# LayerNorm sums of the attention stage on ScalarE, its residual add on GpSimd, and another order of TensorE's work

## The chip, the cores and the metric

The kernel runs on one core of one Trainium2 chip. The metric is device time in microseconds (us), the median of three runs. A core has five instruction queues that run side by side and meet only through semaphores: TensorE (PE; its weight loads are shown as PEld), VectorE (DVE), ScalarE (ACT), GpSimd (POOL) and SyncE (SP), which here only starts DMAs.

## The reference

The input x is 32 sequences of 256 tokens with 128 features, 8192 tokens in all. Three steps follow each other, each on the LayerNorm of the running x, each with a residual add:

```
x = x + 0.5 * ffn(layernorm(x))
x = x + attn(layernorm(x))
x = x + 0.5 * ffn(layernorm(x))

ffn(x)  = gelu(x @ bw1.T + b1) @ bw2.T + b2      # hidden 512; bw = sign(w) * mean|w| of the row
attn(x): q, k, v = x @ q_w.T, x @ k_w.T, x @ v_w.T, cut into 16 heads of E = 8
         lc  = sigmoid(tanh(x @ cs_w1.T + cs_b1) @ cs_w2.T + cs_b2)      # 32 hidden, 16 heads
         lam = clip(sigmoid(decay) * (1 + 0.2 * lc), 0, 0.9995)
         state[e, f] = state[e, f] * lam[e] + k[e] * v[f]      # scan over the 256 tokens
         y[f] = sum over e of q[e] * state[e, f];  result y @ o_w.T
layernorm(x) = (x - mean) / sqrt(var + 1e-5), over the 128 features
```

## The kernel before

Tokens are handled in 8 blocks (NB) of 1024, a block being 4 sequences or 8 tiles (TILES) of 128 tokens. x stays on the chip in `x_res` with tokens on the partitions. There are three stages, FFN, attention, FFN, and each loops over the 8 blocks. All that is matrix work runs with features on the partitions and 1024 tokens in the free dimension, so that each block is normalised in token form (`xn`), transposed by TensorE (`turn_in`, eight 128x128 transposes, L666), worked on, and its result `yT` transposed back (`turn_out`) and added to `x_res`.

PSUM holds four things of 1024 columns: `turn` (one buffer, which the transposes and all projections share in a fixed order, one after the other: each is filled by TensorE and must be drained before the next), `work` (two buffers) and `acc`.

The attention stage of block n is a loop over f, the 8 components of v. In each step f:
- TensorE's `spread_v` (L794) writes v's component f, repeated over e, into `work[f % 2]`. It may do so once the scan of step f-2 has read that buffer.
- VectorE multiplies it with `kT` (L633) and runs the scan along the tokens (L645) into `state[f % 4]`.
- GpSimd multiplies the state with `qT` into `qS[f]` (L283). The scan of step f waits for the product of step f-4.
Behind this, in the same steps f, the engines prepare block n+1 and finish block n-1. TensorE: the transposes of block n+1 in at f=0; then one projection per step through `turn` in the order of ATTN_ORDER (c1, v, c2, v_lo, k, q at f=1 to 6); the head sums over e (`sum_heads`, L807) of the first four products at f=6 and of the last four at f=2 of the next block, the output projection (`out_proj`, L815) at f=3 of the next block, and `turn_out` of that result at f=7. ScalarE drains each of these: `keep_xT` (L356), c1 with a tanh (L457), v (L453), c2 with a tanh and a scaling (L462, L465), v_lo (L455), k (L449), q (L445), `keep_heads` (L366), `result_attn` (L361). v and v_lo are the two parts of v in a reduced format; SyncE moves them by DMA into `xT_hi` and `xT_lo` (L208).

The statistics of LayerNorm for the block that the normalisation is two blocks ahead of (at the end of the stage, those of the second FFN) are VectorE's: in attention `bn_stats` of four tiles at f=0 and four at f=1 (L536, between the product and the scan), and `bn_aggr` of all eight at f=2 (L546). GpSimd makes the inverse deviation and the shift of them (`inverse_std`, four small instructions, L242 to L251, at f=4), and ScalarE normalises the eight tiles at f=6 (`normalise`, L389). The residual add `add_result` (L570), x_res + turn, is VectorE's as well, after the scan of f=6.

The order in which `turn` is used sets much of this: `ATTN_ORDER = ["in", "c1", "v", "c2", "v_lo", "k", "q", "out"]`. For the first block of attention the projections are made in the tail of the first FFN, in the order v, v_lo, c1, c2, k, q (`FIRST_TAIL`). In the FFN stages TensorE computes `hidden` (L711, L712) and `down` (L726, L727, L730), ScalarE the gelu (L403), and VectorE and ScalarE split the gelu into two parts (L414, L582, L590).

Of the kernel before, what the change touches and what calls it, by code (L numbers as in the profile page):

```python
# [7 lines left out]
ALU = mybir.AluOpType  # L8
# [9 lines left out]
def macaron(nc, x, q_w, k_w, v_w, o_w, cs_w1, cs_b1, cs_w2, cs_b2, decay, w1, b1, w2, b2, out):  # L18
# [3 lines left out]
    HID = w1.shape[0]  # L22
    TOKENS = SEQS * T
# [3 lines left out]
    NJ = HID // P  # L27
    assert D == P and HEADS * E == P and BLK % T == 0 and NB % 2 == 0 and NB >= 4 and NJ % 2 == 0 and E % 4 == 0
# [16 lines left out]
    ATTN_ORDER = ["in", "c1", "v", "c2", "v_lo", "k", "q", "out"]  # L45
# [19 lines left out]
    with ExitStack() as ctx:  # L65
# [16 lines left out]
        rstd = sb("rstd", [P, 2, TILES])  # L82
        minus_half = sb("minus_half", [P, TILES])
# [10 lines left out]
        c1 = sb("c1", [DH, BLK])[:]  # L94
# [25 lines left out]
        cs_w2_sb = sb("cs_w2_sb", [P, DH])  # L120
        v_wT = sb("v_wT", [P, P])
        cs_w1T = sb("cs_w1T", [P, DH])
        cs_w2T = sb("cs_w2T", [DH, P])
        cs_b1_sb = sb("cs_b1_sb", [DH, 1])
# [22 lines left out]
        stats_done = sem("stats_done")  # L147
        var_eps_done = sem("var_eps_done")
# [25 lines left out]
        o_w_done = sem("o_w_done")  # L174
        proj_done = sem("proj_done")
# [53 lines left out]
        def _(pool):  # L229
# [7 lines left out]
            def inverse_std(g, par):  # L237

                if not (isinstance(g, int) and g < 3):
                    pool.wait_ge(xn_act_done, g - 2)  # L240
                pool.wait_ge(stats_done, g + 1)
                nc.gpsimd.tensor_scalar(var_eps[:, par, :], mean_var[:, par, :, 1], EPS, None, ALU.add  # L242
                                        ).then_inc(var_eps_done, 1)
# [4 lines left out]
                nc.gpsimd.tensor_tensor(neg_mean_rstd[:, par, :], mean_var[:, par, :, 0], rstd[:, par, :],  # L248
                                        ALU.mult).then_inc(mean_rstd_done, 1)
                pool.wait_ge(mean_rstd_done, g + 1)  # L250
                nc.gpsimd.tensor_scalar(neg_mean_rstd[:, par, :], neg_mean_rstd[:, par, :], -1.0, None, ALU.mult  # L251
                                        ).then_inc(shift_done, 1)
# [8 lines left out]

            inverse_std(0, 0)
# [618 lines left out]
```

## Time and profile before

| | |
|---|---|
| median of 3 runs | 456.82 us (455.24 to 457.25) |
| the profiled execution, its own time | 456.72 us |
| its span, from the first to the last instruction | 454.9 us |
| first FFN, up to the first product of attention | 115.5 us |
| attention, first product to the end of the last scan | 249.7 us |
| second FFN | 89.8 us |
| VectorE busy | 408.2 us, 90% of the span |
| TensorE busy | 384.0 us, 84% |
| ScalarE busy | 267.4 us, 59% |
| GpSimd busy | 242.7 us, 53% |

Spans and starts are counted from the first instruction. A busy share is an average over three stages with different limits, so the attention stage is looked at by itself. "Granted clock" (PEclk) is the share of TensorE's full clock of 2.4 GHz that was granted; its two levels are 2.4 and 1.2 GHz, so that 0.94 is a mean over stretches of both.

### The profile page before, as it was taken

What the parts mean: (1) busy time and instruction counts of PE and PEld (TensorE: products, weight loads), DVE (VectorE), ACT (ScalarE), POOL (GpSimd) and SP (SyncE); (2) the same over time, 40 slices, a digit from 0 to 9 for tenths busy, and PEclk for the clock granted to TensorE, in tenths of its full rate; (3) what the DMA queues carried; (4) which work ended last, traced back from release to release, by engine and by line L of the source; (5) the groups of instructions that cost most, each with busy time, mean ns of one, the idle gap of its engine ahead of it and who ended that gap; (6) DMA issues with size and microseconds to landing.
All of it is one profiled execution on the core that took longest, in us unless ns stands there. A gap on an engine that the chain in (4) does not pass through costs nothing.

```text
span 454.9 us, 4783 instructions
## 1 busy us (share of the span) xinstructions
PE 384.0 (84%) x1535; PEld 212.6 (47%) x1535; DVE 408.2 (90%) x729; ACT 267.4 (59%) x341; POOL 242.7 (53%) x183
## 2 busy tenths in 40 slices
PE   0899999988886987986987879869844689999996
PEld 0667777753333233332332332333311247777774
DVE  5999999950898999999999999999999989999863
ACT  2699999975335244453542543535501459999983
POOL 3254333341377587686695785866956863333300
PEclk9999999999969798898998998989978789999999
DMA  9700000021030120110110301101100000112213
GB/s 240 202 1 1 1 1 0 1 58 34 1 71 25 30 62 1 46 46 0 48 46 1 92 2 46 46 2 47 46 2 0 0 0 1 47 46 78 62 48 92
DMA packets 21168, 17.90 MB, mean 39 GB/s; under 512 B 1524, under 2 KB 18968, under 8 KB 21144
## 3 DMA queue, kind: packets, MB, share of 16 engines
q1 hardware_dynamic: 19216, 16.78, 13.9%
q10 hardware_dynamic: 1928, 0.82, 0.7%
q8 instruction: 12, 0.20, 0.2%
q14 instruction: 12, 0.10, 0.1%
HBM read 5.02 MB, written 4.19 MB: 20 GB/s over the span
## 4 chain that ended last, share of the span: by engine, by line
PE 48%; DVE 44%; ACT 5%; issue 1%; DMA 1%; POOL 1%; DVEq 0%; ACTq 0%; POOLq 0%
DVE state L645 23%; DVE work L633 11%; PE turn L784 8%; PE turn L666 6%; PE work L711 6%; PE work L712 6%; PE acc L730 5%; PE acc L726 4%; PE acc L727 4%; DVE bn L536 3%; DVE x_res L570 3%; PE acc L807 2%; PE work L794 2%; PE turn L776 2%; PE acc L815 1%; DVE gelu_lo L590 1%
## 5 line engine op out<-in xcount | busy, mean ns | idle before, releaser
L283 POOL TENSOR_TENSOR qS<-qT,state 128x1024 f32<-128x1024 f32 x64 | 151.1, 2365 | 74.2 <-DVE state L645 74.2
L645 DVE TENSOR_TENSOR_SCAN state<-lam,work 128x1024 f32<-128x1024 f32 x64 | 145.8, 2278 | 4.4 <-DVE work L633 0.5
L633 DVE TENSOR_TENSOR work<-work,kT 128x1024 f32<-128x1024 f32 x64 | 77.4, 1210 | 12.3 <-PE work L794 12.3
L403 ACT ACTIVATE state<-work,b_sb,alpha 128x1024 f32<-128x1024 f32 x64 | 77.3, 1208 | 14.8 <-PE work L712 14.2
L242 POOL TENSOR_SCALAR var_eps<-mean_var 128x8 f32<-128x8 f32 x24 | 25.0, 1042 | 86.2 <-DVE mean_var L546 85.4
L590 DVE TENSOR_TENSOR gelu_lo<-state,gelu_hi 128x1024 fp32r<-128x1024 f32 x48 | 58.3, 1216 | 9.0 <-ACT gelu_hi L414 8.9
L711 PE MATMUL work<-xT_hi,sign1T 128*128 128x512 f32 x128 | 59.9, 468 | 5.6 <-DVE state L645 4.1
L712 PE MATMUL work<-xT_lo,sign1T 128*128 128x512 f32 x128 | 51.7, 404 | 0.0
L794 PE MATMUL work<-xT_hi,pick_v 128*128 128x512 f32 x64 | 26.6, 501 | 24.6 <-DVE state L645 24.4
L389 ACT ACTIVATE xn<-x_res,neg_mean_rstd,rstd 128x128 f32<-128x128 f32 x92 | 37.8, 488 | 8.9 <-POOL neg_mean_rstd L251 8.9
L536 DVE BATCH_NORM_STATS2 bn<-x_res 128x6 f32<-128x128 f32 x192 | 40.0, 278 | 2.8 <-DMA x_res<-in_L_attn_x 2.8
L245 POOL TENSOR_TENSOR rstd<-var_eps,minus_half 128x8 f32<-128x8 f32 x24 | 41.4, 1726 | 2.0
L726 PE MATMUL acc<-gelu_hi,sign2T 128*128 128x512 f32 x96 | 39.5, 412 | 0.4 <-ACT yT L361 0.3
L784 PE MATMUL turn<-xT,projT 128*128 128x512 f32 x64 | 31.6, 617 | 9.3 <-ACT kT L449 4.9
L727 PE MATMUL acc<-gelu_lo,sign2T 128*128 128x512 f32 x96 | 38.0, 396 | 0.0
L414 ACT CAST gelu_hi<-state 128x1024 fp32r<-128x1024 f32 x32 | 33.6, 1050 | 0.6
L807 PE MATMUL acc<-qS,head_sel 128*32 128x512 f32 x256 | 33.8, 650 | 0.0
L794 PE MATMUL work<-xT_lo,pick_v 128*128 128x512 f32 x64 | 26.9, 503 | 7.6 <-DVE state L645 7.5
L794 PEld LDWEIGHTS work<-xT_hi,pick_v 128*128 128x128 f32 x64 | 11.4, 221 | 46.3 <-DVE state L645 41.2
L570 DVE TENSOR_TENSOR x_res<-x_res,turn 128x1024 f32<-128x1024 f32 x23 | 27.9, 1211 | 5.6 <-PE turn L666 5.6
L711 PEld LDWEIGHTS work<-xT_hi,sign1T 128*128 128x128 f32 x128 | 24.9, 194 | 16.2 <-issue 5.2
L457 ACT ACTIVATE c<-turn,cs_b_sb 32x1024 f32<-32x1024 f32 x8 | 8.8, 1105 | 39.2 <-PE turn L784 39.2
(94 smaller groups left out, 598.8 us busy)
## 6 DMA issues: line engine op xcount, KB each, us to landing
x_res<-in_L_attn_x SPq DMA_DIRECT2D x8, 512.0 KB, 4.6
xT_hi<-v_stage SPq DMA_DIRECT2D x16, 256.0 KB, 3.1
xT_lo<-v_stage SPq DMA_DIRECT2D x16, 256.0 KB, 3.7
out<-x_res SPq DMA_DIRECT2D x7, 512.0 KB, 3.2
qS<-in_L_ffn_w ACTq DMA_DIRECT2D x2, 256.0 KB
out<-x_res SPq DMA_DIRECT2D x2, 256.0 KB, 2.3
state<-in_L_attn_q_w ACTq DMA_DIRECT2D x1, 64.0 KB, 5.4
state<-in_L_attn_k_w ACTq DMA_DIRECT2D x1, 64.0 KB, 4.9
```

What stands on the lines that cost most here:

```text
L283: nc.gpsimd.tensor_tensor(qS[:, f, :], qT[:, par, :], state[:, f % NP, :], ALU.mult).then_inc(qS_done, 1)
L403: nc.scalar.activation(gelu[:, j, :], work[:, j % 2, :], ACT.Gelu, bias=b1_sb[:, j:j + 1], scale=alpha1[:, j:j + 1]).then_inc(work_drained, 1)
L536: ins = nc.vector.bn_stats(bn[:, par, t, :], x_res[:, tile(n, t), :])
L590: nc.vector.tensor_tensor(gelu_lo[:, j, :], gelu[:, j, :], gelu_hi[:, j, :].bitcast(F32), ALU.subtract).then_inc(dve_lo_done, 1)
L633: nc.vector.tensor_tensor(work[:, f % 2, :], work[:, f % 2, :], kT[:, par, :], ALU.mult).then_inc(kv_done, 1)
L645: nc.vector.tensor_tensor_scan(state[:, f % NP, :], lam[:, par, :], work[:, f % 2, :], 0.0, ALU.mult, ALU.add).then_inc(scan_done, 1)
L711: nc.tensor.matmul(work[:, j % 2, half], w, xT_hi[:, par, half], start=True, stop=False)
L712: ins = nc.tensor.matmul(work[:, j % 2, half], w, xT_lo[:, par, half], start=False, stop=True)
L726: nc.tensor.matmul(acc[:, half], w, gelu_hi[:, j, half], start=(j == 0), stop=False)
L727: ins = nc.tensor.matmul(acc[:, half], w, gelu_lo[:, j, half], start=False, stop=(j == NJ - 1))
L784: ins = nc.tensor.matmul(turn[0:rows, half], w, src[:, half], start=True, stop=True)
L794: ins = nc.tensor.matmul(work[:, f % 2, half], pick_v[:, f % (E // 2), :], v_parts[f // (E // 2)][:, par, half], start=True, stop=True)
```

## The change

In the attention stage, for the LayerNorm of the block ahead:
- VectorE's `bn_stats` and `bn_aggr` are gone. ScalarE passes over the eight tiles at f=0 with an accumulated sum (`sums`), and at f=2 makes the negative mean and passes over them again with the squares of the deviations accumulated (`square_sums`). GpSimd's `inverse_std` takes these (three instructions instead of four, at f=3); `normalise` moves from f=6 to f=5.
- The residual add is no longer VectorE's. ScalarE copies the transposed result out of PSUM into `y_tok` at f=7 (`keep_tokens`), and GpSimd adds it to `x_res` (`add_attn`), ahead of its own product of f=7. Its decay clip moves from f=6 to f=5. VectorE waits for the last of these adds before the second FFN.
- TensorE's order: the projections are now v, c1, v_lo, c2, k, q at f=1 to 6; each `sum_heads` is cut into its two halves of 512 columns, the four pieces at f=7 and f=0 (first group of products) and f=2 and f=4 (second group); `out_proj` is cut into a half at f=5 and one at f=6. ScalarE's `keep_heads` moves from f=2 to f=4 and `result_attn` from f=3 to f=6, ahead of q's drain.
- c1, whose result has 32 rows, is made in four column groups of the array, 256 tokens each, so that its tanh runs over 128x256 instead of 32x1024. c2 then takes four matmul sets of 256 tokens with weights that are zero outside one group of 32 rows.
- Before the first FFN: a memset of those weights on GpSimd, a copy of cs_w2 four times over on ScalarE, and four small copies in place of one.

The diff, cut to its core:

```diff
-    ATTN_ORDER = ["in", "c1", "v", "c2", "v_lo", "k", "q", "out"]
+    ATTN_ORDER = ["in", "v", "c1", "v_lo", "c2", "k", "q", "out"]
...
+        def from_act(g):
+            return NB + 2 <= g < 2 * NB + 2
+
+        def dve_stats(g):
+            return g if g < NB + 2 else g - NB
...
+                if from_act(g):
+                    pool.wait_ge(square_sum_done, g - NB - 1)
+                    nc.gpsimd.tensor_scalar(var_eps[:, par, :], square_sum[:, par, :], 1.0 / D, EPS, ALU.mult, ALU.add
+                                            ).then_inc(var_eps_done, 1)
+                else:
+                    pool.wait_ge(stats_done, dve_stats(g) + 1)
...
+            def add_attn(n):
+
+                pool.wait_ge(turn_drained, turn_attn(n, "out", n == NB - 1) + 1)
+                rows = slice((n - 1) % NB * TILES, ((n - 1) % NB + 1) * TILES)
+                nc.gpsimd.tensor_tensor(x_res[:, rows, :], x_res[:, rows, :], y_tok[:], ALU.add
+                                        ).then_inc(x_added, 1)
...
+            nc.gpsimd.memset(cs_w2T[:], 0.0).then_inc(cs_w2T_zero, 1)
...
-                    if f == 4:
+                    if f == 3:
                         inverse_std(NB + n + 2, par)
-                    if f == 6 and not last:
+                    if f == 5 and not last:
                         clip_decay(n + 1, 1 - par)
+                    if f == 7:
+                        add_attn(n)
...
+                nc.scalar.copy(cs_w2_sb[:].rearrange("p (r c) -> p r c", r=REP),
+                               cs_w2_one[:].rearrange("p (r c) -> p r c", r=1).broadcast_to([P, REP, DH])
+                               ).then_inc(o_w_done, 1)
...
-                nc.scalar.copy(cs_w2T[:], acc[0:DH, BANK + P:BANK + 2 * P]).then_inc(prep_act, 1)
+                act.wait_ge(cs_w2T_zero, 1)
+                for i in range(REP):
+                    rows = slice(i * DH, (i + 1) * DH)
+                    nc.scalar.copy(cs_w2T[rows, i, :], acc[rows, BANK + P:BANK + 2 * P]).then_inc(prep_act, 1)
...
-                    nc.scalar.activation(c1, turn[0:DH, :], ACT.Tanh, bias=cs_b1_sb[:, 0:1]
+                    nc.scalar.activation(c1[:], turn[:, 0:CHUNK], ACT.Tanh, bias=cs_b1_sb[:, 0:1]
...
+            def sums(n, par):
+
+                ahead = (n + 2) % NB
+                if ahead == NB - 1:
+                    act.wait_ge(x_added, 1)
+                if ahead < 2:
+                    act.wait_ge(x_added, ahead + 2)
+                for t in range(TILES):
+                    nc.scalar.activation(xn[:, par, t, :], x_res[:, ahead * TILES + t, :], ACT.Identity,
+                                         accum_out=x_sum[:, par, t:t + 1]).then_inc(x_sum_done, 1)
+
+            def square_sums(n, par):
+
+                ahead = (n + 2) % NB
+                act.wait_ge(x_sum_done, (n + 1) * TILES)
+                nc.scalar.mul(neg_mean[:, par, :], x_sum[:, par, :], -1.0 / D).then_inc(neg_mean_done, 1)
+                act.wait_ge(neg_mean_done, n + 1)
+                for t in range(TILES):
+                    ins = nc.scalar.activation(xn[:, par, t, :], x_res[:, ahead * TILES + t, :], ACT.Square,
+                                               bias=neg_mean[:, par, t:t + 1],
+                                               accum_out=square_sum[:, par, t:t + 1])
+                ins.then_inc(square_sum_done, 1)
+
+            def keep_tokens(n, last):
+
+                act.wait_ge(turn_filled, turn_attn(n, "out", last) + 1)
+                if n > 0:
+                    act.wait_ge(x_added, n)
+                nc.scalar.copy(y_tok[:].rearrange("p t d -> p (t d)"), turn[:]).then_inc(turn_drained, 1)
...
+                        sums(n, par)
+                    if f == 6 and not first:
+                        result_attn(1 - par, n)
+                    if not last and 1 <= f <= 6:
+                        project(ATTN_ORDER[f], turn_attn(n, ATTN_ORDER[f]), 1 - par, n)
+                    if f == 2:
+                        square_sums(n, par)
+                    if f == 4 and not first:
                         keep_heads(n)
-                    if f == 3 and not first:
-                        result_attn(1 - par, n)
-                    if f == 6:
+                    if f == 5:
                         normalise(1, n, par, TILES)
+                    if f == 7:
+                        keep_tokens(n, last)
...
-                    if f < 2:
-                        next_norm(1, n, par, lambda g, m, p: tile_stats(g, m, p, f * TILES // 2, TILES // 2))
-                    elif f == 2:
-                        next_norm(1, n, par, lambda g, m, p: moments(g, p, range(TILES)))
...
-                        add_result(turn_attn(n, "out", last), NB - 1 if first else n - 1)
             blocks_landed(dve, ffn(0))
             blocks(dve, attn)
+            dve.wait_ge(x_added, NB)
...
+                elif what == "c1":
+                    for i in range(REP):
+                        ins = nc.tensor.matmul(turn[i * DH:(i + 1) * DH, 0:CHUNK], cs_w1T[:],
+                                               xT[:, i * CHUNK:(i + 1) * CHUNK], start=True, stop=True)
...
+                elif what == "c2":
+                    for i in range(REP):
+                        ins = nc.tensor.matmul(turn[:, i * CHUNK:(i + 1) * CHUNK], cs_w2T[:, i, :], c1[:],
+                                               start=True, stop=True)
...
-            def sum_heads(n, g):
+            def sum_heads(n, g, h):
 
                 pe.wait_ge(qS_done, n * E + (g + 1) * TILED)
                 pe.wait_ge(prep_dve, PICKS)
                 if g == 0:
                     pe.wait_ge(yT_done, 2 * (NB + n))
                 w = head_sel[:, HEADS:3 * HEADS] if g == 0 else head_sel[:, 0:2 * HEADS]
-                for half in HALVES:
-                    for i in range(TILED):
-                        ins = nc.tensor.matmul(acc[i * 2 * HEADS:(i + 1) * 2 * HEADS, half], w,
-                                               qS[:, g * TILED + i, half], start=(g == 0), stop=(g == 1))
-                ins.then_inc(qS_used, TILED)
-
-            def out_proj(n):
+                for i in range(TILED):
+                    ins = nc.tensor.matmul(acc[i * 2 * HEADS:(i + 1) * 2 * HEADS, HALVES[h]], w,
+                                           qS[:, g * TILED + i, HALVES[h]], start=(g == 0), stop=(g == 1))
+                if h == 1:
+                    ins.then_inc(qS_used, TILED)
+
+            def out_proj(n, h):
 
                 pe.wait_ge(heads_done, n + 1)
-                for half in HALVES:
-                    ins = nc.tensor.matmul(acc[:, half], projT[:, 3, :], heads[:, half], start=True, stop=True)
-                ins.then_inc(proj_done, 1)
...
+                    if f == 6 and not first:
+                        out_proj(n - 1, 1)
                     if not last and 1 <= f <= 6:
-                        what = ATTN_ORDER[f]
-                        project(what, turn_attn(n, what))
+                        project(ATTN_ORDER[f], turn_attn(n, ATTN_ORDER[f]))
+                    if f == 0 and not first:
+                        sum_heads(n - 1, 0, 1)
                     if f == 2 and not first:
-                        sum_heads(n - 1, 1)
-                    if f == 3 and not first:
-                        out_proj(n - 1)
-                    if f == 6:
-                        sum_heads(n, 0)
+                        sum_heads(n - 1, 1, 0)
+                    if f == 4 and not first:
+                        sum_heads(n - 1, 1, 1)
+                    if f == 5 and not first:
+                        out_proj(n - 1, 0)
                     if f == 7:
                         turn_out(turn_attn(n, "out", last), NB + n - 1, 1 - par)
+                        sum_heads(n, 0, 0)
+                    if f == 7 and last:
+                        sum_heads(n, 0, 1)
```

## Rows read from the trace of the kernel before

**Rows 1.** the page: busy time, share of the span and instructions of each engine
```profile
PE 384.0 (84%) x1535; PEld 212.6 (47%) x1535; DVE 408.2 (90%) x729; ACT 267.4 (59%) x341; POOL 242.7 (53%) x183
```

**Rows 2.** windows, one per attention block: length, each engine's busy time, PEclk, DMA share, GB/s
```profile
178.73:210.08 31.35, 26.54 (x94) 10.67 (x94) 30.30 (x35) 13.52 (x18) 22.38 (x14) 0.91 0.13 33
...
333.23:365.14 31.91, 17.04 (x62) 6.29 (x62) 31.40 (x36) 7.46 (x12) 21.21 (x12) 0.73 0.00 1
sum 249.68, PE 198.15 PEld 79.97 DVE 243.01 ACT 101.77 POOL 175.33; mean PE 24.77 PEld 10.00 DVE 30.38 ACT 12.72 POOL 21.92
```

**Rows 3.** groups by line: busy us, mean ns of one, idle before, releaser
```profile
L645 DVE TENSOR_TENSOR_SCAN state<-lam,work 128x1024 f32<-128x1024 f32 x64 | 145.8, 2278 | 4.4 <-DVE work L633 0.5
L633 DVE TENSOR_TENSOR work<-work,kT 128x1024 f32<-128x1024 f32 x64 | 77.4, 1210 | 12.3 <-PE work L794 12.3
```

**Rows 4.** timeline, VectorE, end of the third block, start of the fourth
```profile
201.27 1.21 DVE L633 TENSOR_TENSOR work<-work,kT 128x1024 f32<-128x1024 f32 x1
...
205.41 1.22 DVE L570 TENSOR_TENSOR x_res<-x_res,turn 128x1024 f32<-128x1024 f32 x1 [0.54 <-PE turn L666]
206.55 1.23 DVE L633 TENSOR_TENSOR work<-work,kT 128x1024 f32<-128x1024 f32 x1
...
210.08 1.21 DVE L633 TENSOR_TENSOR work<-work,kT 128x1024 f32<-128x1024 f32 x1
...
214.16 1.20 DVE L633 TENSOR_TENSOR work<-work,kT 128x1024 f32<-128x1024 f32 x1
```

**Rows 5.** timeline, VectorE, steps 2 to 4 of the fourth block
```profile
218.24 1.21 DVE L633 TENSOR_TENSOR work<-work,kT 128x1024 f32<-128x1024 f32 x1
...
222.08 1.21 DVE L633 TENSOR_TENSOR work<-work,kT 128x1024 f32<-128x1024 f32 x1
...
225.59 1.21 DVE L633 TENSOR_TENSOR work<-work,kT 128x1024 f32<-128x1024 f32 x1
```

**Rows 6.** timeline, ScalarE: two sums with accumulator, and normalise
```profile
9.66 0.29 ACT L315 ACTIVATE state<-qS 128x128 f32<-128x128 f32 x1
...
9.95 0.29 ACT L315 ACTIVATE state<-qS 128x128 f32<-128x128 f32 x1
...
202.93 3.19 ACT L389 ACTIVATE xn<-x_res,neg_mean_rstd,rstd 128x128 f32<-128x128 f32 x8
```

**Rows 7.** groups by line, columns as in rows 3: ScalarE's table load, GpSimd
```profile
L311 ACT ACT_TABLE_LOAD x1 | 1.3, 1283 | 8.0 <-issue 8.0
...
L283 POOL TENSOR_TENSOR qS<-qT,state 128x1024 f32<-128x1024 f32 x64 | 151.1, 2365 | 74.2 <-DVE state L645 74.2
```

**Rows 8.** timeline, TensorE at the full clock in the third block
```profile
184.84 1.98 PE L784 MATMUL turn<-xT,v_wT 128*128 128x512 f32 x4 [0.22 <-ACT c L457]
186.75 1.93 PE L807 MATMUL acc<-qS,head_sel 128*32 128x512 f32 x16
188.61 0.74 PE L794 MATMUL work<-xT_hi,pick_v 128*128 128x512 f32 x2
```

**Rows 9.** windows, third block into the fourth, columns as in rows 2
```profile
184.80:206.50 21.70, 19.72 (x78) 8.27 (x78) 20.75 (x20) 11.41 (x16) 16.90 (x13) 1.00 0.19 48
206.50:210.10 3.60, 1.06 (x8) 0.86 (x8) 3.50 (x4) 1.01 (x1) 1.30 (x1) 1.00 0.00 0
210.10:215.00 4.90, 4.33 (x8) 1.22 (x8) 4.90 (x8) 1.10 (x1) 3.04 (x2) 0.65 0.00 0
```

**Rows 10.** timeline, tail of the first FFN
```profile
103.17 1.90 PE L784 MATMUL turn<-xT,cs_w1T 128*32 128x512 f32 x4 [0.38 <-DVE x_res L570]
...
105.11 1.10 ACT L457 ACTIVATE c<-turn,cs_b_sb 32x1024 f32<-32x1024 f32 x1 [3.69 <-PE turn L784]
...
106.27 1.98 PE L784 MATMUL turn<-c,cs_w2T 32*128 32x512 f32 x4
```

**Rows 11.** timeline, start of the second FFN
```profile
365.06 1.62 DVE L536 BATCH_NORM_STATS2 bn<-x_res 128x6 f32<-128x128 f32 x8
...
365.22 2.38 POOL L283 TENSOR_TENSOR qS<-qT,state 128x1024 f32<-128x1024 f32 x1 [2.26 <-DVE state L645]
```

More of the change, by code:

```diff
@@ L237, in inverse_std @@
             def inverse_std(g, par):
-                if not (isinstance(g, int) and g < 3):
+                if g >= 3:
                     pool.wait_ge(xn_act_done, g - 2)
-                pool.wait_ge(stats_done, g + 1)
-                nc.gpsimd.tensor_scalar(var_eps[:, par, :], mean_var[:, par, :, 1], EPS, None, ALU.add
-                                        ).then_inc(var_eps_done, 1)
+                if from_act(g):
[4 more added lines that the diff above has]
+                    pool.wait_ge(stats_done, dve_stats(g) + 1)
+                    nc.gpsimd.tensor_scalar(var_eps[:, par, :], mean_var[:, par, :, 1], EPS, None, ALU.add
+                                            ).then_inc(var_eps_done, 1)
                 pool.wait_ge(var_eps_done, g + 1)
@@ L475, in attn @@
                             keep_xT(use)
-                    if not last:
-                        for at, what in ((1, "c1"), (2, "v"), (3, "c2"), (4, "v_lo"), (5, "k"), (6, "q")):
-                            if f == at:
-                                project(what, turn_attn(n, what), 1 - par, n)
-                    if f == 2 and not first:
+                        sums(n, par)
[6 more added lines that the diff above has]
+                    if f == 4 and not first:
                         keep_heads(n)
-                    if f == 3 and not first:
-                        result_attn(1 - par, n)
-                    if f == 6:
+                    if f == 5:
                         normalise(1, n, par, TILES)
+                    if f == 7:
+                        keep_tokens(n, last)
             prep_ffn()
@@ L751, in body @@
                         if j == 1 and phase == 1 and first:
-                            sum_heads(NB - 1, 1)
+                            sum_heads(NB - 1, 1, 0)
+                            sum_heads(NB - 1, 1, 1)
                         if j == 2 and phase == 1 and first:
-                            out_proj(NB - 1)
+                            out_proj(NB - 1, 0)
+                            out_proj(NB - 1, 1)
                         if j >= DOWN_LAG:
@@ L778, in project @@
                                                stop=True)
-                else:
-                    w, src, rows = {"q": (projT[:, 0, :], xT, P), "k": (projT[:, 1, :], xT, P),
-                                    "v": (v_wT[:], xT, P), "c1": (cs_w1T[:], xT, DH),
-                                    "c2": (cs_w2T[:], c1, P)}[what]
+                elif what == "c1":
[6 more added lines that the diff above has]
+                                               start=True, stop=True)
+                else:
+                    w = {"q": projT[:, 0, :], "k": projT[:, 1, :], "v": v_wT[:]}[what]
                     for half in HALVES:
-                        ins = nc.tensor.matmul(turn[0:rows, half], w, src[:, half], start=True, stop=True)
+                        ins = nc.tensor.matmul(turn[:, half], w, xT[:, half], start=True, stop=True)
                 ins.then_inc(turn_filled, 1)
```

51 lines of the change are left out of this document (35 added, 16 removed).

## The prediction, before the result was known

> **What bounds the kernel now.** I read the busy times first: VectorE has 90% of the span, TensorE 84% [rows 1]. Both are averages, so I cut the attention stage into its eight blocks [rows 2]: VectorE is busy 30.3 of 31.35 us in a middle block, and the eight last 249.7 us together. In the groups by line the products (L633) waited for TensorE only once, for 12.3 us, which is the start of the stage [rows 3]; after that VectorE never waits for a matmul of `spread_v`. So attention is a chain on VectorE, and its length is the sum of what VectorE issues. The timeline gives the beat: where nothing stands between them, product follows product after 225.59 - 222.08 = 3.51 us [rows 5], which is 1.21 of product and 2.28 of scan [rows 3] with about 0.02 us of seam. Everything above 8 x 3.51 = 28.1 us in a block is something else of VectorE's.
>
> What that is can be read as differences of product starts. With four `bn_stats` between, 214.16 - 210.08 = 4.08, 0.57 above the beat, twice in a block [rows 4]. With the eight `bn_aggr`, 222.08 - 218.24 = 3.84, 0.33 above [rows 5]. With the residual add, 206.55 - 201.27 = 5.28, 1.77 above, of which 0.54 is a wait for the transposes of `turn_out` [rows 4]. Together 3.24: 28.1 + 3.2 = 31.3, the block's 31.35 [rows 2].
>
> **What the change takes off VectorE.** All three. Rather than the pieces, which differ somewhat from block to block, I take the whole: 249.7 - 64 x 3.51 = 25.0 us [rows 2, 5]. Of it the one `split_lo` of the last block stays; it is an add over 1024 columns like L570, which takes 1.2 us [rows 4], some 1.1 between neighbours. That leaves **23.9 us**, if the four other parties can keep a beat of 3.51 us. That is what the rest of the working is about.
>
> **ScalarE.** It is busy 13.5 us in a block [rows 2]. Added: eight sums. The nearest rows are the weight sums before the first FFN, which follow each other every 9.95 - 9.66 = 0.29 us with their accumulator read [rows 6]: 2.3 us. The eight squares have a bias from memory too; no row shows this form. From below they cost 0.29 like the sums, from above the 3.19 / 8 = 0.40 of `normalise`, which takes bias and scale from memory [rows 6], and a read of the accumulator, some 0.1: 0.5. I take 0.4, 3.2 us, with 0.2 for the negative mean. `keep_tokens` is one more drain of 1.0 us. The tanh of c1 goes from 1.10 us over 1024 columns [rows 10] to 256 columns; between that and 0.29 for 128 columns [rows 6] I put it at 0.4, so 0.7 off. Sum: 13.5 + 2.3 + 3.4 + 1.0 - 0.7 = 19.5 us of 28.1, at most 20.3. It has room, and is no bound by its sum.
>
> If Square should need another table than gelu and tanh, each block has two more table loads, one before the squares and one before c2's tanh, of 1.28 us each [rows 7]: 22.1 us, still below 28.1. I count nothing for it. The Trainium skill (ScalarE: Activation LUTs, Table sets) names relu, copy, identity and abs as found in every set and does not name square among them, and it gives 2.66 us for a switch with its drain; by that, as an estimate, ScalarE would stand at 24.8 us and the sum would be the same.
>
> **GpSimd.** 22.4 us in a block [rows 2]. Added: the residual add over 1024 columns from two SBUF operands, the form of the product with qT, 2.37 us [rows 7]; one small instruction less, 0.2. Sum 24.5 of 28.1, near but below. The add stands before the product of f=7, which thus ends late: if the scan of f=6 ends at time 0, product 6 takes 0 to 2.4, the add 2.4 to 4.8, product 7 (ready at 3.5) 4.8 to 7.2, and product 0 of the next block is ready at 7.0. The late one is wanted by the scan of f=3 (some 16 us) and by the head sums at f=2 (below), so nothing waits.
>
> **TensorE.** The window from v's projection to the next block's first spread ran wholly at the full clock and holds 19.7 us of busy time [rows 9]: all of a block but one spread (0.74, [rows 8]), the transposes in (1.06, [rows 9]) and c1. New c1: 16 matmuls of 512 columns in four column groups take 1.9 us [rows 8], and a quarter of this work is 0.5 us; if the groups did not run side by side it stays 1.9 [rows 10]. c2 streams as many columns as before, the halves of `sum_heads` and `out_proj` as many in all. Sum 19.7 + 0.7 + 1.1 + 0.5 = 22.0, at most 23.4, of 28.1. Single steps are longer than the beat: f=4 to 6 hold a spread, a projection of 1.9 [rows 8] and a half of 1.0, some 3.6 us. But `spread_v` of f may start when the scan of f-2 ends and is wanted one beat later, so TensorE may lag by 3.51 - 0.7 = 2.8 us.
>
> **The handing over of `turn`.** This is the one chain that two engines share. With time 0 at the start of spread 0 and steps every 3.51: transposes in 0.7 to 1.7, ScalarE's `keep_xT` to 2.9, sums to 5.2; v filled 4.2 to 6.1, drained 7.2; c1 7.7 to 8.2, drained 8.7, squares to 12.1; v_lo 11.2 to 13.4, drained 14.4; c2 14.7 to 16.6, tanh to 17.8, scaling 19.1, `keep_heads` 20.1; k 18.2 to 20.1, drained 21.2; `normalise` to 24.4; half of `out_proj` at f=5 from 20.2, the other at f=6 to 22.8, q to 24.7; `result_attn` to 25.4, q drained 26.4; `turn_out` 26.5 to 27.5, `keep_tokens` 28.6; next transposes 29.2 instead of 28.8. That is 0.4 late and is made good in step 1 and 2 of the next block. Spread 6, the latest, is done at 21.8 and wanted at 24.6. GpSimd's `inverse_std` has its squares at 12.1 and starts after product 2 at 16.4, and `normalise` has it by 19. The clip has c2 at 19.1 and starts at 23.4. SyncE's moves of v start one step earlier and those of v_lo one step earlier too. Nothing reaches VectorE.
>
> **Ends.** In the tail of the first FFN, c1 (103.17) to c2 (106.27) takes 3.1 us [rows 10], and the projections behind it set the first product. c1 becomes 0.5 and its tanh 0.4, but four matmuls of `down` (1.2 us) stand between them and c2, so 3.1 becomes 1.6: **1.5 us** off; 0.5 if the column groups do not help. At the other end VectorE now waits for the last residual add, which by the times above ends 4.8 - 3.5 = 1.3 us after the last scan, and product 7 ends as much later; statistics and product started at once before [rows 11]. The second FFN has later waits that take up most of it; I count **0.3 us**, bounds 0 and 1.3. The work added before the first FFN is half a microsecond of small copies, hidden under VectorE's split of the first transposed block; 0 to 0.5.
>
> **Sum.** 23.9 + 1.5 - 0.3 = 25.1 us. The profiled execution took 456.7 us, next to the median of 456.8, so 431.6; I add 0.4 for seams nobody foresees: **432 us**.
>
> **The rivals.**
> 1. *Forecast*: the beat holds in all blocks. 432 us; bounds 429.5 (no loss at the ends and a little less than counted in the start) to 434 (1.0 less at the start, 1.0 more at the second FFN, 0.5 before the first). Chance 0.64.
> 2. *TensorE's clock.* In each block it had one stretch at 1.2 GHz: after a step with 1.06 us of busy time in 3.6 the granted clock was 0.65 over the next 4.9 us [rows 9]. In the new order the emptiest step has 2.1 us (f=2) and the work is spread, so for; but the mean of the last block, with 17.0 us busy in 31.9, was 0.73 [rows 2], so less work per time does cost clock. Low for 3.4 us costs 1.7 us of TensorE's time, which the lag of 2.8 takes up. Low for 7 us over f=4 to 6 costs 3.5 plus what these steps overrun: some 1 us per block. 1 us a block in most blocks: 434 to 441. Chance 0.22. Small stalls of ScalarE's drains (squares at 0.5, table loads) end here too.
> 3. *VectorE waits for half of what it gave up*: GpSimd, the fullest of the rest, slips. It needs 3.6 us more a block before it sets the pace; with 5 it makes the blocks 29.5 and the time 443 us. The products' durations are even, so against. Chance 0.06.
> 4. *No gain*: the stage is held at 31.2 us by another engine and only the start gains: 455 us, 0.03.
> 5. *Slower: the handing over of `turn`.* Fills (1.1 + 1.9 + 0.5 + 2.2 + 3 x 1.9 + 1.1) and drains (7.5) are 20 us, with some 1.5 of semaphores 21.5. ScalarE's other work in a block is 2.3 + 3.4 + 1.2 + 1.0 + 3.2 + 1.0 = 12.1 us. If none of it ran beside a fill, a block would be 33.6, and the time 456.8 + 8 x 2.4 - 1.5 = 474 us. It decides once more than 31.2 - 21.5 = 9.7 of the 12.1 stand in the way; my walk has about 4. Chance 0.05.
>
> **Numbers.** A measurement here cannot tell less than 0.5% (2.3 us) from no change. Rivals 1, 2 and 3 are faster, 4 the same, 5 slower: 0.92, 0.03, 0.05. The range reaches from 429 to 441, which holds 1 and 2.
>
> **What would show it.** Product starts 3.51 us apart through f=6, 7, 0, 1; blocks of 28.1 us and a stage of about 226; VectorE's idle time before L633 only at the start; `spread_v` still released by the scan; GpSimd's product 7 about 1 us late; c1's four matmul sets in 0.5 us; the tanh of c1 near 0.4. It is wrong if `spread_v` is late at f=5 to 7, with VectorE idle behind TensorE, or if squares take more than 0.5 us each.

## The result, and the profile after

The changed kernel took 431.93 us (median, 431.77 to 432.93), the kernel before 456.23 us beside it: a ratio of 0.947, 95% interval 0.944 to 0.950. The profiled execution took 432.0 us, its span is 429.8 us. Forecast were 432 us.

The busy times of the page (share of the span, instructions):

```profile
PE 358.0 (83%) x1599; PEld 211.7 (49%) x1599; DVE 384.4 (89%) x593; ACT 314.7 (73%) x617; POOL 257.8 (60%) x184
PEclk9899999999999999999999999999967999999999
```

VectorE lost 24 us of work and its share hardly changed (89% after 90%) [rows 1]: in attention it is still what is waited for. The second row is the granted clock in 40 slices of the span. The windows of the attention blocks, with the columns of [rows 2]:

```profile
113.47:141.40 27.93, 20.80 (x90) 10.24 (x90) 27.31 (x16) 19.48 (x57) 20.63 (x13) 1.00 0.15 38
141.40:169.89 28.49, 22.99 (x102) 10.66 (x102) 27.28 (x17) 19.30 (x53) 24.34 (x15) 1.00 0.15 38
...
198.03:226.17 28.14, 23.17 (x102) 10.58 (x102) 27.29 (x17) 19.32 (x53) 24.34 (x15) 1.00 0.15 38
...
310.59:339.94 29.35, 16.69 (x62) 6.12 (x62) 28.50 (x18) 13.43 (x42) 23.25 (x13) 0.77 0.00 0
sum 226.47, PE 176.31 PEld 79.87 DVE 219.51 ACT 148.74 POOL 189.99; mean PE 22.04 PEld 9.98 DVE 27.44 ACT 18.59 POOL 23.75
```

A middle block takes 28.14 us where it took 31.35, the stage 226.5 where it took 249.7 [rows 2]. ScalarE stands at 19.3 us in a block (forecast 19.5), GpSimd at 24.3 (24.5), TensorE at 23.2 (22.0, at most 23.4). And the granted clock is 1.00 in each of the first seven blocks; before, it was 0.91 in the third [rows 2] and 0.88 to 0.95 in the seven.

The groups by line that answer to [rows 3, 6, 7] (busy us, mean ns, idle before):

```profile
L710 DVE TENSOR_TENSOR work<-work,kT 128x1024 f32<-128x1024 f32 x64 | 77.3, 1207 | 10.7 <-PE work L874 10.7
...
L530 ACT ACTIVATE xn<-x_res,neg_mean 128x128 f32<-128x128 f32 x64 | 24.8, 388 | 0.3
L520 ACT ACTIVATE xn<-x_res 128x128 f32<-128x128 f32 x64 | 18.8, 298 | 0.0
...
L501 ACT ACTIVATE c<-turn,cs_b_sb 128x256 f32<-128x256 f32 x8 | 3.8, 475 | 11.7 <-PE turn L855 11.7
...
L349 ACT ACT_TABLE_LOAD x1 | 1.3, 1283 | 7.9 <-issue 7.9
...
L285 POOL TENSOR_TENSOR x_res<-x_res,y_tok 128x1024 f32<-128x1024 f32 x8 | 18.9, 2365 | 0.0
```

The product (L710) waited once, at the start of the stage. The table was loaded once in the whole run: Square needs none of its own beside gelu and tanh. The tail of the first FFN and the end of attention, from the timeline:

```profile
102.78 0.64 PE L855 MATMUL turn<-xT,cs_w1T 128*32 128x256 f32 x8 [0.38 <-DVE x_res L647]
...
104.39 1.89 PE L859 MATMUL turn<-c,cs_w2T 128*128 128x256 f32 x8
...
337.66 2.29 DVE L718 TENSOR_TENSOR_SCAN state<-lam,work 128x1024 f32<-128x1024 f32 x1
338.84 2.37 POOL L285 TENSOR_TENSOR x_res<-x_res,y_tok 128x1024 f32<-128x1024 f32 x1
...
341.17 2.35 POOL L320 TENSOR_TENSOR qS<-qT,state 128x1024 f32<-128x1024 f32 x1
341.24 1.64 DVE L613 BATCH_NORM_STATS2 bn<-x_res 128x6 f32<-128x128 f32 x8 [1.30 <-POOL x_res L285]
...
343.57 0.64 PE L886 MATMUL acc<-qS,head_sel 128*32 128x512 f32 x4 [1.51 <-POOL qS L320]
```

From c1 to c2 it is 1.61 us now and was 3.10 [rows 10]. The last add ends 1.3 us after the last scan, and VectorE waits for it; product 7 follows behind it and TensorE's head sums wait for that.

### The profile page after: what moved, and what is told of

Read it like the earlier page. It is cut to its first block, busy times and chain, and to the rows that moved or that the text cites. A ratio compares the mean times of both kernels' runs of the same rounds, so it can differ in the third digit from the quotient of the medians.

```text
span 429.8 us, 5074 instructions
## 1 busy us (share of the span) xinstructions
PE 358.0 (83%) x1599; PEld 211.7 (49%) x1599; DVE 384.4 (89%) x593; ACT 314.7 (73%) x617; POOL 257.8 (60%) x184
## 4 chain that ended last, share of the span: by engine, by line
DVE 57%; PE 35%; POOL 3%; ACT 2%; issue 2%; DMA 1%; DVEq 0%; ACTq 0%; POOLq 0%
DVE state L718 33%; DVE work L710 16%; PE work L783 6%; PE turn L738 6%; PE acc L802 6%; PE work L784 6%; PE acc L798 5%; PE acc L799 5%; DVE xn L633 2%; DVE gelu_lo L667 2%; DVE bn L613 1%; DMA x_res<-in_L_attn_x 1%; POOL qS L320 1%; PE acc L886 1%; POOL rstd L268 1%
## 5 line engine op out<-in xcount | busy, mean ns | idle before, releaser
L710 DVE TENSOR_TENSOR work<-work,kT 128x1024 f32<-128x1024 f32 x64 | 77.3, 1207 | 10.7 <-PE work L874 10.7
L265 POOL TENSOR_SCALAR var_eps<-mean_var 128x8 f32<-128x8 f32 x16 | 22.9, 1434 | 84.7 <-DVE mean_var L623 84.7
L783 PE MATMUL work<-xT_hi,sign1T 128*128 128x512 f32 x128 | 58.9, 460 | 4.2 <-DVE state L718 2.2
L874 PE MATMUL work<-xT_hi,pick_v 128*128 128x512 f32 x64 | 24.4, 462 | 26.7 <-DVE state L718 26.5
L886 PE MATMUL acc<-qS,head_sel 128*32 128x512 f32 x256 | 35.3, 630 | 1.5 <-POOL qS L320 1.5
L874 PEld LDWEIGHTS work<-xT_hi,pick_v 128*128 128x128 f32 x64 | 9.9, 192 | 53.3 <-DVE state L718 45.2
L874 PE MATMUL work<-xT_lo,pick_v 128*128 128x512 f32 x64 | 24.4, 463 | 13.9 <-DVE state L718 13.7
L864 PE MATMUL turn<-xT,projT 128*128 128x512 f32 x64 | 30.3, 595 | 1.3 <-ACT kT L493 1.3
L802 PE MATMUL acc<-state,sign2T 128*128 128x512 f32 x64 | 30.0, 592 | 0.0
L613 DVE BATCH_NORM_STATS2 bn<-x_res 128x6 f32<-128x128 f32 x128 | 26.2, 278 | 4.2 <-DMA x_res<-in_L_attn_x 2.9
L874 PEld LDWEIGHTS work<-xT_lo,pick_v 128*128 128x128 f32 x64 | 9.9, 195 | 40.5 <-DVE state L718 40.5
```

Of the source, the lines that this page charges most:

```text
L710: nc.vector.tensor_tensor(work[:, f % 2, :], work[:, f % 2, :], kT[:, par, :], ALU.mult).then_inc(kv_done, 1)
L783: nc.tensor.matmul(work[:, j % 2, half], w, xT_hi[:, par, half], start=True, stop=False)
L802: ins = nc.tensor.matmul(acc[:, half], w.bitcast(F32), gelu[:, j, half], start=(j == 0), stop=(j == NJ - 1))
L874: ins = nc.tensor.matmul(work[:, f % 2, half], pick_v[:, f % (E // 2), :], v_parts[f // (E // 2)][:, par, half], start=True, stop=True)
```

## The experiments

Eleven kernels, and the changed one once more. The two parts of VectorE's saving came first, then what carries them, then what is left.

**The residual add back on VectorE**

```diff
-                    if f == 7:
-                        add_attn(n)
...
-                    if f == 7:
-                        keep_tokens(n, last)
...
+                    if f == 6:
+                        add_result(turn_attn(n, "out", last), NB - 1 if first else n - 1)
...
-            dve.wait_ge(x_added, NB)
```

> The changed kernel with the residual add put back on VectorE after the scan of f=6 (no y_tok, no add on GpSimd). Theory (attention is the sum of what VectorE issues): each block grows by the 1.1 us that the add took where it had not to wait, 8 x 1.1 = 9, so 432 + 9 = 441 us, products 4.6 us apart around the add and 3.51 elsewhere. Rival (GpSimd's longer queue was part of what holds the stage): less than 9 us is lost, 432 to 438. Rival (the transposes out come too late for VectorE at f=6): more than 12 us lost, 444 or more, with VectorE idle before the add.

441.5 us (440.8 to 442.1). In every block the step of the add is 4.62 us, where a step without it is 3.51: 1.11 a block. The theory holds.

**The statistics back on VectorE**

```diff
-                        sums(n, par)
...
-                    if f == 2:
-                        square_sums(n, par)
...
+                    if f < 2:
+                        next_norm(1, n, par, lambda g, m, p: tile_stats(g, m, p, f * TILES // 2, TILES // 2))
+                    elif f == 2:
+                        next_norm(1, n, par, lambda g, m, p: moments(g, p, range(TILES)))
```

> The changed kernel with the statistics put back on VectorE (bn_stats at f=0 and 1, bn_aggr at f=2), ScalarE's two passes gone, the add still on GpSimd. Theory: 0.57 + 0.57 + 0.33 = 1.47 us a block, 11.8 in all: 443.7 us. Rival (ScalarE's 5.8 us more a block cost something now): less than 10 us is lost, below 442. The sum of this loss and that of the kernel with the add put back should be near the whole gain less the start, 21 of 24 us.

443.1 us (442.8 to 444.7), in a middle block steps of 4.08, 4.08 and 3.83 us at f=0 to 2. The two losses, 9.6 and 11.2, add to 20.8 of the 24.3 gained.

**The new order alone**: both of these edits together.

> The new order of TensorE and ScalarE and the new c1, but statistics and residual add both on VectorE as before. Theory: the start gains its 2 us, and the add no longer waits for the transposes of turn_out in the first four blocks (about 2.5 us); the rest of VectorE's chain is as long as before: 452 to 453 us. Rival (the order itself speeds the stage through TensorE's clock): below 450 us.

452.6 us (450.9 to 453.7), ratio to before 0.990 (0.984 to 0.996). The first product is at 113.5 us, and no add waits for its transposes any more: its step is 4.62 in all blocks, where before it was 5.90 in the first and 5.28 in the second and third. So the order and the new c1 by themselves give some 4 us, and the rival (below 450 us) falls. The granted clock is 1.00 in seven blocks here too. Whether the order or the clock took the waits of the add away is not shown; a block whose add did not wait before took 30.7 us then and takes 30.7 now.

**The offloads in the old order**

```diff
-    ATTN_ORDER = ["in", "v", "c1", "v_lo", "c2", "k", "q", "out"]
+    ATTN_ORDER = ["in", "c1", "v", "c2", "v_lo", "k", "q", "out"]
...
+                    if f == 2 and not first:
+                        sum_heads(n - 1, 1, 0)
+                        sum_heads(n - 1, 1, 1)
+                    if f == 3 and not first:
+                        out_proj(n - 1, 0)
+                        out_proj(n - 1, 1)
+                    if f == 6:
+                        sum_heads(n, 0, 0)
+                        sum_heads(n, 0, 1)
```

(On ScalarE `keep_heads` at f=2, `result_attn` at f=3, `normalise` at f=6.)

> The changed kernel with TensorE's and ScalarE's order of before (c1, v, c2, v_lo, k, q; both halves of the head sums together at f=6 and f=2, both of the projection at f=3; normalise at f=6), statistics and add still off VectorE. Theory (TensorE and ScalarE have room in any order): 432 to 433.5 us. Rival (the even slots are what makes the offloads pay): steps of 4.5 us on TensorE with ScalarE's squares between the drains make spread_v late; 436 us or more, with VectorE idle behind TensorE. The granted clock shows beside it whether the old order brings back one low stretch per block.

437.8 us (436.2 to 438.9): the theory falls, the rival holds. VectorE's waits in this kernel, and TensorE's timeline in the third block (172.20 to 201.99 us) and the fourth, with one product between them:

```profile
DVE work L710 <- PE work L874: 16.9, 9, 10.7
...
176.45 3.29 PE L864 MATMUL turn<-xT,v_wT 128*128 128x512 f32 x4
179.67 2.15 PE L886 MATMUL acc<-qS,head_sel 128*32 128x512 f32 x16
181.75 0.74 PE L874 MATMUL work<-xT_hi,pick_v 128*128 128x512 f32 x2
182.33 1.89 PE L859 MATMUL turn<-c,cs_w2T 128*128 128x256 f32 x8
...
198.46 1.23 DVE L710 TENSOR_TENSOR work<-work,kT 128x1024 f32<-128x1024 f32 x1 [1.08 <-PE work L874]
...
206.25 1.88 PE L864 MATMUL turn<-xT,v_wT 128*128 128x512 f32 x4
...
210.49 1.89 PE L859 MATMUL turn<-c,cs_w2T 128*128 128x256 f32 x8
```

VectorE waits nine times: once at the start of the stage, and eight times in its blocks, 6.2 us in all. v's projection takes 3.29 us in the third block, at the low clock, and 1.88 in the fourth at the full one; both halves of the head sums stand behind it, and spread 3 comes at 181.75, 5.9 us after spread 2. Product 3 is still on time. But c2 starts 10.1 us after the start of the third block and 8.5 us after that of the fourth, and all that TensorE does behind it is as much later: the steps of products 4, 5 and 7 are 0.2, 0.3 and 1.2 us too long, together the 1.6 us by which c2 was late. Such a stretch comes in every second block, and these have steps of up to 5.23 us in the first and 4.68 in the later ones.

**c1 whole again**: 32 rows by 1024 columns.

```diff
-                    nc.scalar.activation(c1[:], turn[:, 0:CHUNK], ACT.Tanh, bias=cs_b1_sb[:, 0:1]
+                    nc.scalar.activation(c1[0:DH, :], turn[0:DH, :], ACT.Tanh, bias=cs_b1_sb[0:DH, 0:1]
...
+                    for half in HALVES:
+                        ins = nc.tensor.matmul(turn[0:DH, half], cs_w1T[:], xT[:, half], start=True, stop=True)
```

> The changed kernel with c1 as before: 32 rows by 1024 columns, tanh over 32x1024, c2 from 32 rows. Theory: TensorE and ScalarE have room for 1.4 and 0.6 us more a block, so only the start of the stage loses its 1.5 to 2.0 us: 433.5 to 434 us, stage length unchanged at 226.5. Rival (c1's few columns let the clock fall): low stretches return in each block, and if these reach VectorE the stage is longer than 228 us and the time 435 or more.

434.6 us (434.4 to 437.3). The first product is at 114.97, 1.5 us later, as the theory has it. But the stage is longer too: in the profiled execution (span 435.5 us, at the upper end of the runs) four blocks have steps of 3.64 to 4.64 us, and the granted clock over the stage is 0.90, against 0.97 in the changed kernel: six of the first seven blocks have a low stretch (0.89 to 0.94). Both hold in part; of the 2.7 us in the median 1.5 are the start.

**More work on ScalarE**: the eight squares twice, and three times.

```diff
+                for t in range(K * TILES):        # K = 1, and K = 2
+                    nc.scalar.activation(spare[:, t, :], x_res[:, ahead * TILES + t % TILES, :], ACT.Square,
+                                         bias=neg_mean[:, par, t % TILES:t % TILES + 1],
+                                         accum_out=spare_sum[:, t:t + 1])
```

> The changed kernel with the pass of eight squares done twice at f=2 (one pass into a spare tile), 3.1 us more for ScalarE in a block: 19.7 + 3.1 = 22.8 of 28.1. Theory (room on ScalarE and in the handing over of turn): 432 to 433 us. Rival (the handing over of turn is near its limit): the drain of v_lo at f=3 and all behind it are 3 us late, spread_v is late at f=6 or 7; 8 x 1 us or more, 440 us.

443.2 us (440.8 to 446.1): the rival. 3.1 us more a block, on an engine with 8.8 us to spare in each, cost 11 us in all.

> The pass of squares done three times, 6.2 us more for ScalarE: 25.9 of 28.1 us. By its sum ScalarE still fits, so 432 to 434 us if only sums count. By the handing over of turn it does not: the drain of v_lo ends about 21 instead of 14.4 on the clock of the forecast's walk, and c2, k, q and the transposes out follow 4 to 5 us late, more than the 2.8 us that spread_v may lag, so that each block takes 2 to 3 us more: 448 to 456 us with VectorE idle behind TensorE.

468.6 us (467.6 to 469.5), slower than the kernel before (ratio 1.026, interval 1.021 to 1.031). The blocks take 32.5 to 34.1 us, and nearly all of the excess is one step: product 5 comes up to 9.4 us after product 4. That is 4 to 6 us more a block, where 2 to 3 were expected.

Where the first of the two loses it, in its timeline and in windows (columns as in [rows 2]):

```profile
243.72 0.99 ACT L501 CAST v_stage<-turn 128x1024 fp32r<-128x1024 f32 x1
244.76 3.78 PE L867 MATMUL turn<-c,cs_w2T 128*128 128x256 f32 x8 [2.35 <-ACT v_stage L501]
...
250.33 0.73 PE L882 MATMUL work<-xT_lo,pick_v 128*128 128x512 f32 x2
251.10 1.23 DVE L718 TENSOR_TENSOR work<-work,kT 128x1024 f32<-128x1024 f32 x1 [2.47 <-PE work L882]
...
237.00:241.50 4.50, 3.63 (x16) 1.43 (x8) 4.40 (x3) 4.47 (x23) 2.76 (x2) 1.00 0.47 117
241.50:248.30 6.80, 4.28 (x10) 2.83 (x10) 6.59 (x5) 3.21 (x14) 6.36 (x5) 0.65 0.31 77
```

TensorE waits 2.35 us for v_lo's drain, then c2 and the head sums run at the low clock (granted 0.65 in this stretch), c2 in 3.78 us where it takes 1.9, and spread 5 is 2.5 us too late for VectorE. At the full clock c2 takes 1.9 us and a half of the head sums 1.06, here 3.78 and 1.93: the low clock alone costs more than these 2.5 us.

**The same with the head sums ahead of c2**

```diff
+                    if f == 4 and not first:
+                        sum_heads(n - 1, 1, 1)
                     if not last and 1 <= f <= 6:
                         project(ATTN_ORDER[f], turn_attn(n, ATTN_ORDER[f]))
-                    if f == 4 and not first:
-                        sum_heads(n - 1, 1, 1)
```

> The kernel with the squares done twice (443 us), with the piece of the head sums at f=4 put ahead of c2 instead of behind it, so that TensorE has 0.9 us of work while ScalarE is at the squares and the spread of f=5 comes 0.9 us earlier behind c2. Theory (the extra 3.1 us were lost because TensorE waits there for v_lo's drain and then runs c2 at the low clock): the wait before product 5 shrinks from 2.5 us to 1.5 or less, and goes if the clock stays up: 433 to 438 us. Rival (the handing over of turn as a whole is the bound): 443 us as before.

433.6 us (432.8 to 433.9), 9.6 less for two lines that moved. Its timeline and a block's window:

```profile
238.88 1.07 PE L894 MATMUL acc<-qS,head_sel 128*32 128x512 f32 x8
239.36 0.99 ACT L501 CAST v_stage<-turn 128x1024 fp32r<-128x1024 f32 x1
...
240.41 1.99 PE L867 MATMUL turn<-c,cs_w2T 128*128 128x256 f32 x8 [0.46 <-ACT v_stage L501]
...
226.00:254.20 28.20, 22.88 (x104) 10.74 (x102) 27.35 (x17) 22.18 (x68) 24.47 (x15) 1.00 0.15 38
```

c2 waits as before for the drain, but TensorE has the head sums to do until then, the clock stays full, and product 5 waits no more. Only the first block, which has no head sums to bring forward, keeps a step of 4.92 us, behind a low stretch (granted clock 0.94). The rival falls.

**Fewer waits between product and scan**

```diff
-                    if not (first and f < NP):
-                        dve.wait_ge(qS_done, n * E + f - NP + 1)
+                    if f % 2 == 0 and not (first and f < NP):
+                        dve.wait_ge(qS_done, n * E + f - NP + 2)
```

> The changed kernel where VectorE waits for GpSimd's product only at even f, for one product more, which covers the odd f too. In the first steps of the stage, where no such wait stands between product and scan, products are 3.44 us apart instead of 3.51. Theory (a second wait between product and scan costs 0.07 us): 32 steps shorter by 0.07, 2.2 us: 429.7 us. Rival (the 3.51 is set by GpSimd's use of the same memory, which starts in those steps as well): no change, 432 us.

429.9 us (429.1 to 431.6); its steps are 3.44 and 3.52 in turn, so the rival, GpSimd's use of the same memory, falls. The changed kernel was then run again, beside the next two and the kernel with the head sums ahead:

> The changed kernel once more, beside the three below: 431.9 us, products 3.51 us apart; it is the base for differences below one per cent.

431.8 us (431.5 to 432.5).

**All other waits ahead of the product**

```diff
+                    if not (first and f < NP):
+                        dve.wait_ge(qS_done, n * E + f - NP + 1)
+                    if f == 0:
+                        dve.wait_ge(lam_done, n + 1)
                     dve.wait_ge(work_filled, s + 1)
                     nc.vector.tensor_tensor(work[:, f % 2, :], work[:, f % 2, :], kT[:, par, :], ALU.mult
                                             ).then_inc(kv_done, 1)
-                    if not (first and f < NP):
-                        dve.wait_ge(qS_done, n * E + f - NP + 1)
-                    if f == 0:
-                        dve.wait_ge(lam_done, n + 1)
                     dve.wait_ge(kv_done, n * E + f + 1)
```

> The changed kernel with VectorE's waits for GpSimd's product and for the decay moved ahead of the product, so that only the wait for the product itself stands between product and scan. Theory (a second wait instruction there costs 0.07 us, a third 0.03, and one ahead of the product is taken while the scan runs): all products 3.44 apart, 60 x 0.07 + 8 x 0.03 = 4.4 us less than the changed kernel, 427.5 us. Rival (a wait costs as much wherever it stands): 432 us. Rival (the sequencer then reaches the wait for spread_v later): also 432 us.

427.0 us (426.9 to 427.3), 4.9 less than the changed kernel beside it. All steps but the one of `split_lo` are 3.44 to 3.48. Some 0.4 of the 4.9 us are not the waits': the changed kernel has one step of 3.87 us, told below, which this one does not have. In its timeline the scan starts 1.24 us after the product:

```profile
220.43 1.21 DVE L714 TENSOR_TENSOR work<-work,kT 128x1024 f32<-128x1024 f32 x1
221.67 2.29 DVE L717 TENSOR_TENSOR_SCAN state<-lam,work 128x1024 f32<-128x1024 f32 x1
223.87 1.21 DVE L714 TENSOR_TENSOR work<-work,kT 128x1024 f32<-128x1024 f32 x1
```

In the changed kernel it is 1.31 (222.66 to 223.97), and its chain of waits shows a piece of VectorE's queue, the wait of L717, between the two:

```profile
222.74 1.14 DVE work L710
223.88 0.03 issue
223.90 0.02 DVEq L717
223.93 0.04 issue
223.97 2.29 DVE state L718
```

**The last add behind product 7**

```diff
-                    if f == 7:
+                    if f == 7 and not last:
                         add_attn(n)
...
+                if last:
+                    add_attn(n)
...
+                    if phase == 1 and n == 1:
+                        dve.wait_ge(x_added, NB)
...
-            dve.wait_ge(x_added, NB)
```

> As the kernel with the waits ahead, and in the last block GpSimd makes product 7 before the residual add, while VectorE waits for the last add only in the second block of the second FFN. Theory (product 7, 1.2 us late behind the add, sets the head sums and with them the start of the second FFN): 1.2 us less, 426.3 us, VectorE's statistics start with the end of the scan. Rival (the low clock there or ScalarE's gelu sets the start): no change to the kernel with the waits ahead, 427.5 us.

426.0 us (425.7 to 427.2), 0.95 less than the kernel with the waits ahead and 5.8 less than the changed kernel: the best version, ratio to before 0.933 (0.930 to 0.936). VectorE's statistics start with the end of the scan.

## Why the prediction was right, step by step

**VectorE's chain sets attention: shown.** Putting either part back costs what the step differences of [rows 4, 5] say: 9.6 us for the add (8 x 1.11 = 8.9), 11.2 for the statistics (8 x 1.47 = 11.8). Neither kernel has the gap of 0.4 told next; in their profiles the stage grew by 8.7 and 11.2 us.

**23.9 us from the stage: 23.2 measured.** 0.7 less, most of it in two places: at the seam of two blocks the third wait makes a step 3.55, and once, in the second block, a step is 3.87, with VectorE idle for 0.4 us between product and scan, for no wait that the profile shows. The kernel before and seven of the twelve runs of the experiments have such a step once, five do not. What it is stays open.

**1.5 us from the start: 2.0.** c1 to c2 gave 1.49 of it. 0.4 is there before c1 starts (102.78 against 103.17), somewhere in the first FFN, which the edits touch only in its preparations; it was not followed. The last 0.1 lies behind c2. The column groups do run side by side: the new c1 is shown with 0.64 us where the whole one has 1.90.

**0.3 us lost at the second FFN: 0.1.** From the last scan to the end of the span it is 89.9 us, before 89.8. The mechanism was right, the add ends 1.3 us after the scan; before the change the head sums there also started 3.6 us after the scan, behind transposes at the low clock, so the lateness replaced another one. Taking the lateness away gave 0.95 us.

**The sum and the reserve of 0.4 us.** All terms together: 23.2 + 2.0 - 0.1 = 25.1 us of span, against 25.1 in the forecast before the reserve; the sum was met in part because two terms erred in opposite ways. The reserve had nothing to cover in this span. By the sum alone the time would have been 431.6 us; the four runs took 431.8 to 432.9, so that 432 fits them better is luck.

**TensorE's sum was 1.2 us low**, 22.0 against 23.2 measured, and not for the reason of its upper bound, a c1 whose column groups do not help. The forecast read the window of 21.7 us in [rows 9] as all of a block but one spread. In the timeline of the kernel before only six of the eight spreads lie in it (those at 178.87 and 183.57 us do not), so a further 0.74 us [rows 8] belonged into the sum. The rest was not followed.

**ScalarE's row-based prices held.** Sums follow each other every 0.29 us, squares every 0.39 (forecast 0.4), the tanh took 0.475. The Trainium skill (ScalarE: Activation LUTs, Table sets) left open whether square shares the table; the one table load of the whole trace says that it does here.

**Rival 2, the clock, was judged wrongly in kind.** It was priced as a hazard that the new order might bring. In the trace the change takes it away: 1.00 in seven blocks, where each block had a low stretch. And it is no detail: the forecast held ScalarE and TensorE to have room because of their sums, 19.5 and 22.0 of 28.1. The old order has the same sums and loses 5.8 us, and 3.1 us more a block on ScalarE lose 11. In both, TensorE first stands idle, for a scan (2.13 us) in the first and for a drain (2.35 us) in the second, then runs at the low clock with several microseconds of work in front of the next spread. Moving the head sums ahead of c2 took nearly all of the second loss away with ScalarE's work unchanged, so it was not ScalarE's load. The move by itself brings spread 5 some 0.9 us forward, of the 2.5 that were missing; the rest came with the clock, which was 1.00 after it and 0.65 before.

What lets the clock fall stays open. The order alone does not settle it: in the new order, a whole c1 brings low stretches back in six of the first seven blocks, and with the statistics on VectorE four of the seven have one (0.94), which there costs nothing, for no step of VectorE gets longer. Idle time alone does not explain it either. From the timelines of TensorE with the statistics on VectorE, with the order alone, and with c1 whole:

```profile
210.39 0.93 PE L878 MATMUL work<-xT_hi,pick_v 128*128 128x512 f32 x2 [1.93 <-DVE state L722]
211.12 1.91 PE L854 MATMUL turn<-xT,v_wT 128*128 128x512 f32 x2
...
213.83 0.73 PE L871 MATMUL work<-xT_hi,pick_v 128*128 128x512 f32 x2 [1.92 <-DVE state L714]
214.40 1.02 PE L847 MATMUL turn<-xT,v_wT 128*128 128x512 f32 x2
...
183.79 2.28 PE L858 MATMUL turn<-c,cs_w2T 32*128 32x512 f32 x4 [0.95 <-ACT v_stage L499]
...
188.88 3.51 PE L863 MATMUL turn<-xT,projT 128*128 128x512 f32 x4
```

After the same wait of 1.9 us the same two matmuls take 1.91 us in the first kernel and 1.02 in the second, and in the third the clock falls behind a wait of 0.95 us. The clock was not varied by itself.

**Rival 5, the handing over of `turn`**, decides somewhere between 3.1 us (443 us) and 6.2 us (469 us) more on ScalarE. The forecast's bound lies between them: 9.7 us in the way against some 4 in its walk, so 5.7 more. But the forecast's 21.5 us and what stands in the way (4 and 3.1, 4 and 6.2) add to blocks of 28.6 and 31.7 us for these two kernels, and measured were up to 30.7 and 34.1: some 2 us a block were missing from it. In both, c2 ran at the low clock and took 3.78 us, where the sum has it with 1.9. The walk through the slots was right for the changed kernel, at the full clock: counted from spread 0 of the fourth block (194.75 us), v starts at 4.0 us (walk 4.2), v_lo at 11.1 (11.2), c2 at 14.6 (14.7), k at 18.1 (18.2), and the next transposes at 28.7 (29.2).

## What to carry to other kernels

When one engine's chain sets a stage, the gain of moving work off it can be read as differences of start times in its own timeline, with everything else checked for fit. But check the fit by order and not by sums alone: here 3 us of added work in each block, on an engine busy for 69% of it, cost 11 us in all, because TensorE idled meanwhile, then ran at the low clock and had the critical instruction queued behind a long one. Giving it something to do ahead of the wait took nearly all of that back. And between two dependent instructions on the critical engine leave only the wait that belongs there; the others can stand before the first of them.

## What the runs showed of the hardware

- A second wait between two dependent VectorE instructions cost 0.07 us although its semaphore had long been reached (3.51 against 3.44 us a step); ahead of the first instruction, where the previous scan was running, it cost nothing: steps of 3.45 us, some 4.4 us over 64 of them. The forecast took 3.51 for the beat of the hardware.
- TensorE's granted clock depended on the order and form of nearly the same work: 0.88 to 0.95 a block before, 1.00 after, 0.89 to 1.00 with the old order or with c1 whole. In the last block, without projections, it was 0.77 (0.59 when the same kernel was run again), and VectorE's steps there were the same in both.
- Activations with an accumulator output cost 0.29 us for 128x128 and 0.39 with a bias from memory, including a separate instruction that reads the accumulator (0.19 us, of which half overlaps).
